# Eight small copies into the query stack, issued from another engine's queue

## The diff under test

The eight copies QS<-mT_sb move from SyncE's program to ScalarE's, each right behind the PSUM copy that writes mT_sb for that unit. ScalarE waits for its own copy's semaphore and then issues. The places of all other instructions stay as they were.

```diff
@@ SyncE's program
-            def stack_m(u):
-
-                b, qt = UNIT_AT[u]
-                sp.wait_ge(mT_ready, u + 1)
-                sp.dma_start(QS[KR:KM, b, :, P * qt:P * (qt + 1)], mT_sb[:, u, :]).then_inc(m_stacked[u], 16)
-
@@
             for j in range(PARTS):
                 for part in (HI, MID, LO):
                     stack_k(j, part)
-                    if (j, part) == (2, HI):
-                        stack_m(0)
                     stack_q(j, part)
-                    if (j, part) == (3, HI):
-                        stack_m(2)
-                if j >= 2:
-                    stack_m(2 * j - 3)
-            for u in range(4, UNITS):
-                stack_m(u)
             for u in range(UNITS):
                 store_out(u)
@@ ScalarE's program
+            def stack_m(u):
+
+                b, qt = UNIT_AT[u]
+                act.wait_ge(mT_ready, u + 1)
+                act.dma_start(QS[KR:KM, b, :, P * qt:P * (qt + 1)], mT_sb[:, u, :]).then_inc(m_stacked[u], 16)
+
@@
                 for u in at(ACT_AT, "copy_mT", place):
                     copy_mT(u)
+                    stack_m(u)
```

## The computation

```python
def block(x, Wq, Wk, Wv, Wo, weight, disha):       # x: 16 x 512 x 256, float32
    x = x + layernorm(attention(layernorm(x)))
    x = x + layernorm(ffn(layernorm(x)))
    return x

def attention(x):
    q = (x @ Wq.T).reshape(b, s, 16, 16).transpose(0, 2, 1, 3)
    k, v = (x @ Wk.T), (x @ Wv.T)                  # 4 heads each, repeated 4 times
    scores = einsum('bhqd,bhkd->bhqk', q, k) * 16 ** -0.5 + causal    # -inf above the diagonal
    probs = softmax(scores)
    return (probs @ v).reshape(b, s, 256) @ Wo.T

def ffn(x):
    pooled = x.reshape(..., 4, 64).sum(axis=-2)
    return x @ weight.T + pooled @ disha
```

## Baseline

| what | before |
|---|---|
| device time, median of 3 runs | 130.94 us (130.89 to 132.6) |
| span of the profiled execution, slowest core (core 3) | 130.8 us |
| spans of the eight cores | 125.7 to 130.8 us |
| TensorE busy | 110.0 us (84%) |
| VectorE busy | 93.0 us (71%) |
| ScalarE busy | 74.2 us (57%) |
| GpSimd busy | 55.0 us (42%) |
| chain that ended last, by engine | PE 62%, DMA 15%, DVE 7%, SPq 7%, ACT 3% |
| of it, the copies QS<-mT_sb | 5% |
| of it, the issues of QS<-q_split (L337) and KS<-k_split (L329) on SyncE | 5% and 1% |

### One profiled run, no edit

One profiled execution on the slowest core, in us unless ns is written; L12 is line 12 of the kernel. 1 busy time (PEld: TensorE's weight loads), 2 busy tenths in 40 slices (PEclk: granted clock), 3 DMA queues, 4 the chain that ended last, 5 costly groups with the idle time before them and its releaser, 6 DMA issues.

```text
span 130.8 us, 2115 instructions; the slowest of 8 cores (125.7 to 130.8 us)
## 1 busy us (share of the span) xinstructions
PE 110.0 (84%) x616; PEld 59.4 (45%) x616; DVE 93.0 (71%) x279; ACT 74.2 (57%) x162; POOL 55.0 (42%) x124
## 2 busy tenths in 40 slices
PE   1907969249999988996999999999999999998760
PEld 0205748135787634433355543644325644425440
DVE  5057879908198897896999987969779656025892
ACT  4501266500246816975846978797958799982100
POOL 6024655300134965484606743556036608141311
PEclk9999999975799999999999999999999999999998
DMA  2892019999906977240000000000000040002002
GB/s 46 225 276 94 12 42 134 119 123 110 100 0 108 110 84 127 70 92 7 0 4 0 0 8 4 0 0 0 4 5 0 0 167 3 0 5 80 0 0 80
DMA packets 11651, 7.31 MB, mean 56 GB/s; under 512 B 1416, under 2 KB 11336, under 8 KB 11640
## 3 DMA queue, kind: packets, MB, share of 16 engines
q1 hardware_dynamic: 11272, 6.69, 32.6%
q10 hardware_dynamic: 272, 0.39, 1.2%
q0 software_dynamic: 96, 0.10, 0.7%
HBM read 2.10 MB, written 1.05 MB: 24 GB/s over the span
## 4 chain that ended last, share of the span: by engine, by line
PE 62%; DMA 15%; DVE 7%; SPq 7%; ACT 3%; issue 3%; POOL 1%; POOLq 0%; DVEq 0%
PE ps_o L507 13%; PE ps_work L485 12%; PE ps_work L459 11%; PE ps_e L423 6%; DMA QS<-q_split 5%; DMA QS<-mT_sb 5%; DMA x_sb<-x 5%; SPq L337 5%; PE ps_e L539 4%; PE ps_e L556 3%; PE ps_work L465 3%; PE ps_o L405 2%; PE ps_e L520 2%; DVE ln_stats L819 1%; SPq L329 1%
## 5 line engine op out<-in xcount | busy, mean ns | idle before, releaser
L643 ACT ACTIVATE PT<-ps_work 128x512 f32<-128x512 f32 x80 | 42.7, 614 | 5.5 <-PE ps_work L485 5.2
L780 DVE CUSTOM_DVE_ANT_0 masked_scores<-ps_work,causal 128x384 bf16<-128x384 f32 (+1 forms) x64 | 36.3, 620 | 5.8 <-PE ps_work L459 4.9
L459 PE MATMUL ps_work<-KS,QS 96*128 96x128 bf16 (+3 forms) x128 | 27.1, 313 | 4.6 <-DMA QS<-q_split 4.5
L977 POOL TENSOR_SCALAR_AFFINE_SELECT PT<-PT 128x512 f32<-128x512 f32 x32 | 19.4, 634 | 14.3 <-ACT PT L643 14.2
L485 PE MATMUL ps_work<-QS,KS 99*128 99x512 bf16 x80 | 23.3, 381 | 2.0 <-DMA QS<-mT_sb 1.9
L925 POOL TENSOR_TENSOR ln_rstd<-ln_veps,powexp 128x1 f32<-128x1 f32 (+1 forms) x20 | 11.6, 579 | 27.2 <-DVE ln_veps L823 15.6
L507 PE MATMUL ps_o<-PT,V 128*32 128x512 f32 x160 | 20.9, 603 | 0.0
L774 DVE TENSOR_REDUCE m_raw<-ps_work 128x2 f32<-128x512 f32 (+1 forms) x24 | 15.4, 684 | 7.7 <-PE ps_work L465 7.7
L459 PEld LDWEIGHTS ps_work<-KS,QS 96*128 96x128 bf16 x128 | 11.9, 104 | 15.8 <-issue 5.9
L485 PEld LDWEIGHTS ps_work<-QS,KS 99*128 99x128 bf16 x80 | 6.9, 97 | 15.0 <-DVE m_raw L780 3.8
L423 PE MATMUL ps_e<-xT,wqkv_sb 128*128 128x256 f32 x32 | 10.3, 480 | 0.0
(11 more groups left out here) (85 smaller groups left out, 144.6 us busy)
## 6 DMA issues: line engine op xcount, KB each, us to landing
QS<-q_split SPq DMA_DIRECT2D x24, 128.0 KB, 4.6
x_sb<-x SPq DMA_DIRECT2D x4, 256.0 KB, 7.6
block_out<-outb SPq DMA_DIRECT2D x8, 128.0 KB, 1.8
KS<-k_split SPq DMA_DIRECT2D x21, 32.0 KB, 4.3
wout_sb<-wout SPq DMA_DIRECT2D x1, 512.0 KB, 7.9
wqkv_sb<-wqkv ACTq DMA_DIRECT2D x1, 384.0 KB, 6.7
dish_sb<-dish SPq DMA_DIRECT2D x1, 128.0 KB, 8.4
QS<-mT_sb SPq DMA_DIRECT2D x8, 12.0 KB
```

The lines of the kernel that those rows point to most:

```text
L459: last = nc.tensor.matmul(bank[:, w * i:w * (i + 1)], QS[0:KR, b, h0 + i, P * qt:P * (qt + 1)], KS[0:KR, b, (h0 + i) // HG, 0:w], start=(i ...
L643: nc.scalar.activation(PT[:, s % RING, :], work_bank("s", s)[:], ACT.Exp).then_inc(exp_done, 1)
L780: nc.vector.tensor_tensor_reduce(out=masked_scores[:, n % 3, 0:w], in0=bank[:, 0:w], in1=causal[:, S - w:S], scale=1.0, scalar=NEG, op0=AL ...
L977: nc.gpsimd.affine_select(out=v, in_=v, compare_op=ALU.is_ge, fill=0.0, base=0, pattern=[[0, HG], [1, P]], channel_multiplier=-1).then_inc ...
```

## Timing with the edit

The edit cost 1.6% of the run time.

| | before | with the change |
|---|---|---|
| device time, median of 4 runs each | 131.49 us (130.89 to 132.6) | 134.13 us (133.67 to 134.45) |
| ratio of the two | | 1.0162, 95% interval 1.0111 to 1.0213 |
| span of the profiled execution | 130.8 us (core 3) | 132.3 us (core 6), of an execution that took 134.11 us |
| busy: TensorE, VectorE, ScalarE | 110.0, 93.0, 74.2 us | 110.7, 92.8, 74.2 us |

The kernel became slower, by 1.62%, which is 2.1 us of 131.49. The ratio is formed from runs in the faster of the chip's two states and is not the quotient of the two medians, which is 1.020 (2.6 us). The interval reaches a little beyond 2%. No engine has noticeably more work to do.

The account below looks back on a forecast made before the run. TensorE was taken as busy almost without a gap from about 60 to 118 us, so only its gaps move the time. Closed gaps and late issues gave 130.94 - 1.95 + 1.4 = 130.4 us, between 129.0 and 132.0.

Parts of the forecast that it names:

- TensorE's waits for the maxima of units 1 and 3 are what the change can gain.: First scores of units 1 and 3: TensorE waits 0.75 and 1.20 us for row maxima; only these two gaps belong to the change.
- Unit 3's copy is held by SyncE's queue, and from ScalarE it lands in time: -1.20 us.: Unit 3's scores: issued by ScalarE at 54.8, the copy lands near 57.4, before TensorE asks at 58.95; -1.20 us.
- Unit 1's copy lands in 2.61 us from a queue of its own: -0.75 us.: Unit 1's scores: copy lands at 48.15, before TensorE asks at 48.69; -0.75 us, or nothing if shared DMA engines hold it.
- The first four issues go mostly into idle time.: ScalarE, units 0 to 3: issues of 0.76 us fall ahead of or between the two gaps, mostly into idle time.
- Late issues: nothing for unit 4, 0.3, 0.4 and 0.7 us for units 5, 6 and 7.: Dense ScalarE, units 4 to 7: TensorE waits for exponentials through five banks and the product with the values; +1.4 us together.
- The way to the slower side: unit 1's gap stays and each late issue costs its whole 0.76 us, 132.8 us.: Unit 1's gap stays and four late issues each push TensorE by 0.76 us: +3.0 against -1.2, ending at 132.8 us.

## Review

### Why the prediction failed

The main cause of the outcome: an issue of a small DMA copy stops ScalarE for 0.73 us, and at units 6 and 7 TensorE can't bridge that stop. It can fill the five PSUM banks ahead, then it waits for the first exponential behind the issue, 0.51 us at unit 6 and 1.02 us at unit 7; the kernel before has no such gap there. With only the copies of units 4 to 7 moved the kernel lost 1.7 us (ratio 1.0129, 1.0071 to 1.0188). With SyncE issuing all of them and ScalarE doing a plain copy of about the same length at those four places it lost 1.8 us (1.0139, 1.0104 to 1.0175). The whole change lost 2.1 us (1.0162). The rest came from the first four copies, 0.6 us when they alone were moved (1.0044, 1.0020 to 1.0067).

Below, "the front" is the stretch from ScalarE's PSUM copy of unit 1's maxima to that of unit 4's, and "the back" is the one from there to the last copy of outputs out of PSUM. Forecast were 130.4 us and no change beyond 2%, by -1.95 us at the front and +1.4 us at the back. Step by step:

- *TensorE's waits for the maxima of units 1 and 3 are what the change can gain.* Right as a place to look. The gaps were 0.75 and 1.20 us on the profiled core, but the second differs by core, from 0.35 to 1.34 us with a mean of 0.87, so its size was high as a figure for the kernel.
- *Unit 3's copy is held by SyncE's queue, and from ScalarE it lands in time: -1.20 us.* Right about the wait, which is gone in the kernel after. But with this one copy moved and nothing else the kernel gained only 0.2 us, not clear of noise (ratio 0.9982, 0.9956 to 1.0007), since ScalarE's next copy out of PSUM came late and TensorE waited 0.78 us for it on the slowest core, and up to 1.16 us on the others.
- *Unit 1's copy lands in 2.61 us from a queue of its own: -0.75 us.* Wrong. It took 3.62 us (issued 44.69, landed 48.31) against 3.86 us before, and 0.51 of the wait of 0.75 us stayed on the slowest core; on only three of the eight was it gone. The prediction named the shared DMA engines as the way in which this could fail, and the runs bear it out in part: with the first four copies issued by ScalarE but SyncE's large copies held back to their old places, this copy took 3.3 to 3.5 us and the wait was 0.21 to 0.37 us on the eight cores. Even so it never came near 2.61 us. The Trainium skill says in "DMA: Bandwidth & Descriptors", section "Issuing engines are not separate DMA queues", that copies run on the same 16 DMA engines and interleave, whichever engine started them. The trace agrees with that: 3.62 us from ScalarE's queue, 3.86 us from SyncE's.
- *The first four issues go mostly into idle time.* This is the step that failed, and it weighs most. Unit 2 was never looked at, because nothing waited there before. Its issue stopped ScalarE for 0.73 us in the midst of exponentials, and TensorE idled 0.61 us. And its copy, issued at 50.51, took 4.97 us, so that TensorE idled another 1.11 us. SyncE used to wait for the maxima before it issued the small copies. With these waits gone, its large copies of the last queries and keys began 1.8 us earlier (measured from the PSUM copy of unit 1's maxima) and ran without a break, and met unit 2's copy. When SyncE kept its waits, with the first four copies issued by ScalarE all the same, the 1.11 us went, the copy landed in at most 3.74 us, and the kernel ended at 0.9984 (0.9943 to 1.0025) in place of 1.0044. The front lost 0.4 us, on the profiled cores and by the medians of the eight cores, where the forecast had it win 1.95.
- *Late issues: nothing for unit 4, 0.3, 0.4 and 0.7 us for units 5, 6 and 7.* The mechanism and its places were right, the size too small. From each PSUM copy of maxima to the next, and from the last of them to the last copy of outputs, the time is longer than before by 0.0, 0.16, 0.67 and 1.20 us for units 4 to 7: 2.0 us instead of 1.4, the same on every core. The term counted the issue as 0.76 us. What ScalarE loses is its overlap as well: before, the exponential began 0.22 us after the start of the PSUM copy, and after, 1.12 us behind it at unit 6 and 1.42 us at unit 7.
- *The way to the slower side: unit 1's gap stays and each late issue costs its whole 0.76 us, 132.8 us.* On the slowest core the greater part of unit 1's gap did stay (0.51 of 0.75 us). The late issues cost 2.0 us and not 3.0, and unit 2's two gaps were missing from this way too: 1.0162 times the 130.94 us that it started from would be 133.1 us.

Together the front was off by 2.3 us and the back by 0.6 us. That is the distance between -0.55 us as forecast and the +2.4 us by which the two profiled stretches grew (21.27 + 53.53 against 20.90 + 51.51). The forecast also started from 130.94 us, the median of three runs, and with a fourth the median is 131.49; so 0.55 us of the distance to 134.13 us is the base and no step of the argument.

### What to carry to other kernels

An issue of a DMA copy is no busy time in the profile but takes its engine all the same: price it at what the engine can't start meanwhile, 0.9 to 1.2 us here, and look up for each place how many buffers the engines around it have in hand. Before a gap of one profiled core is booked as a gain, read the same gap on the other cores: here it went from 0.35 to 1.34 us within one execution. A queue that stops to wait may pace what stands behind it; when its waits are taken out, ask what then runs earlier and what it meets, above all at places where nothing waited before. A small copy gets out of the order of a busy queue by changing the issuer, but not out of the traffic of the DMA engines.

### What the runs showed of the hardware

- ScalarE's issue of a 12 KB copy took 0.73 us, much as SyncE's 0.76 us. The Trainium skill ("DMA: Bandwidth & Descriptors", "Issuing engines are not separate DMA queues") calls the time to initiate a copy usually small relative to the copy itself; here it was 0.73 us beside 3.6 to 5.0 us to landing, and the greater part of the kernel's loss came from it.
- The first issue by ScalarE after its weight load at the start of the kernel was longer than the later ones, wherever it stood: 1.36 us at unit 0 (at 37.45), 1.21 us when it stood at unit 3 or unit 4, 1.35 us when it stood at unit 6. What makes it longer wasn't tried.
- A 12 KB copy from ScalarE's queue landed in 3.62 us and in 4.97 us beside SyncE's copies of queries and keys, and the second of them in at most 3.74 us when SyncE's last large copies were held back.
- The last of SyncE's large issues ahead of unit 3's copy took about 0.6 us on some cores and 1.5 to 2.0 us on others of the same execution. What makes the difference wasn't tried.
- At unit 7 of the kernel after, 0.39 us lie between the end of the issue and the next exponential (104.84, 105.23), where the other places show 0.10 us (91.67, 91.77). It is so on every core: from unit 7's PSUM copy to the last copy of outputs the time is 15.39 us, and 15.09 us with only the last four copies moved. This stays open; it accounts for 0.3 us of the 2.0.
